# Feed-forward layers as side items of the attention, with the batches in two halves

## The edit

The batches are split into two halves of four (two token tiles of 112). A stage is one layer's attention for one half: four groups, 48 slots. While a stage runs, the feed-forward layer of the stage before it (the other half) and the norm and queries of the stage after it (which belong to that other half again) are put into its slots as further side items; the list gives each a time in slots. They use the same three rotating banks. All their matmuls but one small transpose go through by_columns, in weights of 32 columns, over half the tokens. Gelu and silu are made from tanh in several steps on ScalarE, VectorE and (gelu) GpSimd instead of one ScalarE function. The groups 8 and 12 (LATE) take all their score maxima in an additional slot after the group before them, since their queries come late. The last stage's feed-forward layer runs after all groups. Weights are loaded in pieces tied to the same list.

```diff
-def aux_slots(g):
+def prepare(s, t):
+    plan = [(t, ("aggr", s, 3)), (t + 0.67, ("norm", s, 3)), (t + 1.67, ("turn", s, 3)), (t + 2.67, ("q_norm", s, 0)),
+            (t + 3, ("q_parts", s, 0)), (t + 3.33, ("q_parts", s, 1))]
+    return plan + [(t + 4 + p, ("q_hi", s, p)) for p in range(len(q_pieces(s)))]
+
+def experts(s, t, pace, lag):
...
+    for e in range(E):
+        at_ = max(t + 0.33, first) + pace * e
+        plan += [(at_, ("hidden", s, 2 * e)), (at_ + 0.33, ("hidden", s, 2 * e + 1))]
+        if l != 1:
+            if l == 0:
+                plan.append((at_ + 0.67, ("square", s, e)))
+            plan += [(at_ + (1.67 if l == 0 else 0.67), ("cube", s, e)), (at_ + lag - 0.67, ("gelu", s, e))]
+        down = at_ + lag
+        plan.append((down, ("down", s, e)))
...
+def chain(s):
...
+    plan = [(4.33, ("out", s, 0)), (4.67, ("aggr", s, 0)), (5.33, ("norm", s, 0))]
+    if l == 0:
...
+        for i in range(4 * HT):
+            t = 9.67 + i
+            plan += [(t, ("self_s", s, i)), (t + 1.67, ("self_t", s, i)), (t + 3, ("self_o", s, i))]
...
+        more, end = experts(s, 25.33, 1.8, 3.5)
...
+        more, end = experts(s, 7.33, 2.3, 1.67) if l == 1 else experts(s, 7.33, 2, 2.67)
+    plan += more
+    if s + 2 < STAGES:
+        plan += prepare(s + 2, end + 0.33)
...
+def side_work(g):
...
+    for t, item in chain(g // GS - 1):
+        slot = int(t + 1e-6) - KT * (g % GS)
+        if 0 <= slot < KT:
+            put(slot, int((t + 1e-6) % 1 * 3), item)
+        elif slot >= KT and g % GS == GS - 1:
+            put(KT, BEFORE, item)
+    if late:
+        put(KT, BEFORE, ("qn", g + 1, 0))
+        for n in range(KS * chunks(g + 1)):
+            put(KT, BEFORE, ("S", g + 1, n))
...
```

On TensorE, the items and the main loop:

```diff
+                elif kind == "hidden":
+                    pe.wait_ge(weights_in[e % SLOTS], weights_count(s, e))
+                    for k in range(2):
+                        w = (e % SLOTS) * 1024 + (2 * j + k) * P
+                        last_ = by_columns(ps[:, bk, k * HTOK:(k + 1) * HTOK], weights[:, w:w + P], yT[:, cols])
+                elif kind == "down":
...
+                    for t in range(HT):
+                        for c in range(FC):
+                            w = (i % SLOTS) * 1024 + F + c * D
+                            last_ = by_columns(ps[0:T, bk, t * D:(t + 1) * D], hT[:, i % 2, c, local[t]], weights[:, w:w + D],
+                                               start=c == 0, stop=c == FC - 1)
...
+            scores(0, 0)
+            for g in range(G):
+                for kt, slot in enumerate(side_work(g)):
+                    for item in slot[BEFORE]:
+                        side(item)
+                    if kt + 1 < KT:
+                        scores(g, kt + 1)
+                    elif g + 1 < G and kt == (KT if g + 1 in LATE else KT - 1):
+                        scores(g + 1, 0)
+                    for item in slot[BETWEEN]:
+                        side(item)
+                    if kt < KT and (g or kt):
+                        values(g - (kt == 0), (kt - 1) % KT, 0)
+                    for item in slot[HALFWAY]:
+                        side(item)
+                    if kt < KT and (g or kt):
+                        values(g - (kt == 0), (kt - 1) % KT, 1)
+            values(G - 1, KT - 1, 0)
+            values(G - 1, KT - 1, 1)
+            for item in last():
+                side(item)
```

The gelu, on ScalarE (hidden and cube), GpSimd (square) and VectorE (cube and gelu):

```diff
+                    for k in range(2):
+                        c = 2 * j + k
+                        A(hT[:, e % 2, c, :], ps[:, bk, k * HTOK:(k + 1) * HTOK], ACT.Relu if l == 1 else ACT.Identity,
+                          bias=b1[:, MOE[l], e, c:c + 1]).then_inc(act_step, 1)
...
+                        A(inner[:, i % 2, :], inner[:, i % 2, :], ACT.Tanh, scale=TANH_A * TANH_B).then_inc(act_step, 1)
...
+                        A(inner[:, i % 2, :], u, ACT.Tanh, scale=0.5).then_inc(act_step, 1)
...
+                    TT(inner[:, b, :], u, u, ALU.mult).then_inc(pool_step, 1)
...
+                    STT(inner[:, i % 2, :], inner[:, i % 2, :], 1.0 / TANH_A, u, ALU.add, ALU.mult).then_inc(dve_step, 1)
...
+                    STT(u, inner[:, i % 2, :], 1.0, u, ALU.add, ALU.mult).then_inc(dve_step, 1)
```

## What the kernel has to compute

```python
x = x + _L0_xattn_ref(_layernorm(x), ctx, ctx, ...)   # softmax(Q K^T / sqrt(8)) V, then Wo
x = x + _L0_ffn_ref(_layernorm(x), ...)   # self-attention over 56 tokens, then top-2 of 8 experts, gelu
x = x + _L1_xattn_ref(_layernorm(x), ctx, ctx, mask, ...)
x = x + _L1_ffn_ref(_layernorm(x), ...)   # top-2 of 8 experts, relu
x = x + _L2_xattn_ref(_layernorm(x), ctx, ctx, tri, pad, ...)
x = x + _L2_ffn_ref(_layernorm(x), ...)   # 16 gated experts make q, k, v; causal attention; gated output
x = x + _L3_xattn_ref(_layernorm(x), ctx, ...)
x = x + _L3_ffn_ref(_layernorm(x), ...)   # silu router, top-2 of 8 experts, silu
```

## Baseline

| | before |
|---|---|
| time, median of 3 | 1225.01 us (1224.58 to 1230.62) |
| profiled execution, its own time | 1228.92 us |
| its span | 1227.0 us |
| TensorE (PE) busy | 1081.6 us, 88% |
| VectorE (DVE) busy | 771.1 us, 63% |
| ScalarE (ACT) busy | 612.6 us, 50% |
| GpSimd (POOL) busy | 158.1 us, 13% |
| mean granted clock of TensorE | 0.948 |
| one masked maximum on VectorE (L1236), 112x500 | 674 ns |
| one exponential on ScalarE (L950), 125x896 | 918 ns |

### Profiler output for the unedited kernel

One profiled execution on the slowest core, in us unless ns is written; L12 is line 12 of the kernel. 1 busy time (PEld: TensorE's weight loads), 2 busy tenths in 40 slices (PEclk: granted clock), 3 DMA queues, 4 the chain that ended last, 5 costly groups with the idle time before them and its releaser, 6 DMA issues.

```text
span 1227.0 us, 53451 instructions
## 1 busy us (share of the span) xinstructions
PE 1081.6 (88%) x24224; PEld 824.7 (67%) x24224; DVE 771.1 (63%) x1932; ACT 612.6 (50%) x836; POOL 158.1 (13%) x107
## 2 busy tenths in 40 slices
PE   6799899697987999999797799999976789999798
PEld 2477677475755888788574587877745466777567
DVE  8777775543157777774336687887376577786212
ACT  3576667142325655556232465555601366767432
POOL 5221110310012111100003211110000131210000
PEclk9899999777998999999899899999987899999899
DMA  6533234100211233233222023332320213231011
GB/s 192 146 86 91 85 99 114 38 1 14 87 53 33 74 88 90 76 93 84 54 84 71 32 76 88 85 79 67 92 54 1 77 25 107 75 94 43 2 52 43
DMA packets 32868, 87.16 MB, mean 71 GB/s; under 512 B 8736, under 2 KB 11797, under 8 KB 32514
## 3 DMA queue, kind: packets, MB, share of 16 engines
q1 hardware_dynamic: 32642, 83.75, 24.5%
HBM read 46.62 MB, written 0.23 MB: 38 GB/s over the span
## 4 chain that ended last, share of the span: by engine, by line
PE 59%; issue 19%; DVE 12%; ACT 8%; POOL 1%; DMA 1%; SPq 0%; POOLq 0%; DVEq 0%; ACTq 0%
PE ps L596 32%; PE ps L734 7%; PE ps L829 7%; PE ps L845 7%; ACT khi L929 3%; DVE mx_part L1240 3%; ACT probs L950 3%; DVE klo L1212 2%; DVE masked_scores L1236 2%; PE ps L701 1%; PE ps L801 1%; DVE big L1163 1%; PE ps L877 1%; ACT big L989 1%; PE ps L650 1%
## 5 line engine op out<-in xcount | busy, mean ns | idle before, releaser
L950 ACT ACTIVATE probs<-ps 125x896 f32<-125x896 f32 x384 | 350.0, 918 | 256.6 <-PE ps L596 255.9
L596 PE MATMUL ps<-khi,qn 128*32 128x500 f16 (+1 forms) x2880 | 288.1, 383 | 27.7 <-DVE klo L1212 11.1
L596 PE MATMUL ps<-qb,kq 128*32 128x224 f16 x6144 | 291.4, 262 | 5.0 <-ACT qb L942 4.0
L734 PE MATMUL ps<-probs,v_aug 125*32 125x112 f32 x6144 | 291.2, 260 | 3.2 <-issue 2.3
L1236 DVE CUSTOM_DVE_ANT_0 masked_scores<-ps,mask_q 112x500 f32<-112x500 f32 x384 | 242.2, 674 | 48.7 <-PE ps L596 47.5
L734 PEld LDWEIGHTS ps<-probs,v_aug 125*32 125x32 f32 x6144 | 209.3, 111 | 72.6 <-issue 52.2
L1240 DVE TENSOR_REDUCE mx_part<-ps 128x1 f32<-128x500 f32 x336 | 209.3, 672 | 47.7 <-PE ps L596 47.7
L596 PEld LDWEIGHTS ps<-qb,kq 128*32 128x32 f16 x6144 | 198.6, 98 | 21.7 <-issue 9.4
L596 PE MATMUL ps<-mask_t,id_mask 128*32 128x224 bf16 x3072 | 174.2, 262 | 0.8 <-issue 0.7
L596 PEld LDWEIGHTS ps<-khi,qn 128*32 128x32 f16 (+1 forms) x2880 | 96.0, 95 | 73.0 <-issue 18.5
L1212 DVE SCALAR_TENSOR_TENSOR klo<-ps,xb,khi 128x500 f16<-128x500 f32 x96 | 70.8, 739 | 90.3 <-ACT khi L929 89.1
(11 more groups left out here) (239 smaller groups left out, 1038.1 us busy)
## 6 DMA issues: line engine op xcount, KB each, us to landing
ctxT<-in_ctxT SPq DMA_DIRECT2D x32, 750.0 KB, 4.4
kq<-khi SPq DMA_DIRECT2D x256, 93.8 KB, 2.5
weights<-in_moe SPq DMA_DIRECT2D x24, 512.0 KB, 3.8
kq<-klo SPq DMA_DIRECT2D x128, 93.8 KB, 2.6
xw<-in_xw SPq DMA_DIRECT2D x4, 448.0 KB, 5.0
weights<-in_qkv SPq DMA_DIRECT2D x1, 1536.0 KB, 6.9
mask_u<-in_mask SPq DMA_DIRECT2D x16, 82.0 KB
mask_u<-in_pad SPq DMA_DIRECT2D x16, 82.0 KB
```

Source lines behind the costliest of these rows:

```text
L596: last = mm(out_[m:m + n], weights_[:, m:m + n], moving, start=start, stop=stop)
L734: last = mm(ps[32 * j:32 * j + 32, BANK_PV, r * T:(r + 1) * T], v_aug[0:KK, g % 2, kt, t8, :], probs[0:KK, n % N_PROBS, t8 * T:(t8 + 1) * ...
L950: A(probs[0:KK, n % N_PROBS, :].rearrange("p (a c) -> p a c", a=2), ps[0:KK, 2 * k:2 * k + 2, 0:448], ACT.Exp).then_inc(exp_done, 1)
```

## A guess before measuring

TensorE was taken to bound the kernel everywhere. 37 us before the first attention, 777 attention, 297 moved matmuls, minus 28 filled idling, plus 12 last feed-forward, 20 late groups and 35 new waits: 1150 us, range 1090 to 1210.

## On the chip

New time over old: 1.0588, so slower.

The changed kernel takes 1300.12 us (median of 4, 1298.1 to 1303.23) where the kernel before took 1227.82 us beside it (median of 4): a ratio of 1.0588 [1.0539, 1.0637], 5.9% slower. The profiled execution took 1298.1 us, at a mean granted clock of 0.961 (before 0.948).

A forecast was written before the change was run, and what follows sets the result against it.

The forecast's parts named there:

- TensorE bounds the kernel everywhere: Whole kernel: TensorE sets the pace, busy 720 of 777 us in attention; the change removes only its idling or slow running.
- Moved matmuls at the same price in pieces of 32 columns: Feed-forward matmuls in the attention's slots: cost the same there as at full clock, an estimated 297 us.
- Half of the 57 us that TensorE idles in the attention gets filled: Attention stretches: moved matmuls fill about half of TensorE's 57 us of idling, minus 28 us.
- Two late groups: Two groups whose maxima run ahead of their scores unhidden: about 20 us added.
- New waits and the longer activations: Attention slots: shared PSUM banks, in-order queues, and gelu and silu by tanh on VectorE, ScalarE, GpSimd add about 35 us.
- The last feed-forward, which runs alone: Kernel end: the last half's feed-forward still runs alone, about 12 us over its matmuls.
- The way named to the other side: Some 330 feed-forward items each wait 0.4 us for a bank: 130 us instead of 35, 1245 us; slower overall given 0.11.

## Review

### Why the forecast had the wrong sign

The forecast was 1150 us, from 1225: that the feed-forward matmuls move into the attention's slots and cost there what they cost at full clock. The kernel took 1300.12 us, 150 more. Three costs made it slower than before; but most of the 150 us is a gain that did not come, also where these costs are taken away.

**The main cause of the loss** lies in the two stages that carry layer 0's feed-forward (a self-attention and eight gelu experts). They take 398.5 us, and the same work apart took 352. Three costs more than make it up, and each was measured by taking it away alone: two stage ends in which the next queries come too late for their maxima to be hidden, 30.4 us; the gelu of layer 0 in five steps on three engines, 25.7 us; and expert weights that arrive late, 25.2 us (with most of the loads left out), about 17 of it in the slots of these experts. Without all three the kernel took 1217.70 us, 82.4 us less, which is their sum to 1.1 us, and the two stages took 330.5. The first two come with the change as it is built (the half's own feed-forward is finished only at the end of the stage that hides it, and the one ScalarE function was replaced); the third goes with the order of SyncE's queue, in which twelve key transfers, 9.1 us of issuing, stand ahead of a load at each of the three visible waits. The Trainium skill, in "DMA: Bandwidth & Descriptors", section "Issuing engines are not separate DMA queues", says that issuing from several engines saves only the issue time, which is usually small beside the transfer itself. One issue is smaller than its transfer in this trace too (0.76 us on average, against 2.5 us from the issue of a key transfer to its landing, in the median); but twelve of them add up to more than the 3.7 us in which a load of 512 KB landed after its own issue.

**The step that failed for the gain** was "TensorE bounds the kernel everywhere". It was read from a busy share: 720 of 777 us in the attention. But when one VectorE instruction of 739 ns was taken out of the kernel before (it makes the low part of the keys out of a rotating bank, 96 times), which left TensorE its matmuls, the kernel became 42.9 us faster. So part of the attention's time hung on VectorE, which clears the rotating banks and takes the maxima. It had time left (149 of 209 us busy in the second attention), but its work came late: it goes in program order, VectorE stood 89.1 us before this step until ScalarE had made the high part of the keys, and without the step TensorE's waits for the finished maxima behind it fell from 27.8 to 7.8 us. The change put more work for VectorE (877.4 us busy against 771.1) and more users of the same three banks into these slots. Without the three costs TensorE still idles 157.0 us, more than the 145.4 before, though the stretches between the attentions are filled; by all rows of its waits 101.9 us of that are for VectorE, and before it was 94.6. With the three costs above taken away the kernel was 0.8% faster than before; with VectorE's step taken out of both kernels, it took 1156.1 against 1182.8 us, 2.3% less.

**The terms of the sum.** The forecast held 1040 us of TensorE at work (720 in the attention, 297 moved, 23 at the start) and so 110 us of idling. The profile has 1088.7 and 207.5 us, 49 and 97 more. With the three costs taken away it has 1057.7 and 157.0; with VectorE's key step gone as well 1046.9 and 107.0, near the forecast's 110, of which 55 stood for costs that are left out here. Without the 55 (20 for the late groups and 35 for new waits) the forecast would have been 1095; the kernel without the three costs took 1217.70. So of the 150 us some 123 are gain that did not come, and some 27 are the three costs beyond their terms (the 35 held waits for banks too, so the split is rough).

- *Moved matmuls at the same price in pieces of 32 columns, 297 us:* the price nearly held. By the forecast's own measure, busy time times granted clock, all matmuls together are an estimate of 1025 us at full clock before and 1046 after. What they did not get was full clock throughout: the mean went from 0.948 to 0.961 only, and fell to 0.74 and 0.71 in the two late ends.
- *Half of the 57 us that TensorE idles in the attention gets filled, minus 28:* it did not. Layers 1 and 2 came out level: 304.9 us for layer 1's two stages against 306.5 apart, and 284.9 against 280.5 for layer 2's.
- *Two late groups, 20:* 30.4 us measured.
- *New waits and the longer activations, 35:* far too small. The gelu, which was counted in here, alone cost 25.7 us, and the waits for banks behind VectorE's key and maximum steps rose from 22.1 to 66.0 us. The late weights, 25.2 us, stood in no term.
- *The last feed-forward, which runs alone, 12 over its matmuls:* TensorE idles 16.4 of the 51.2 us behind the last exponential.

**The way named to the other side** (each of some 330 items waits 0.4 us for a bank, 1245 us) had the right mechanism for VectorE, and the waits measured are a third of its size: 44 us more instead of 130, while TensorE's waits for a group's finished maxima fell by 13. By itself it did not make the kernel slower: without the three costs, with such waits still in it, the kernel was 0.8% faster. It took part of the gain, and the three costs made the loss.

What stays open: why 2.3% and not 6% were left with these costs and VectorE's step gone was not taken apart further, nor whether it is the time of VectorE's step or its standing behind ScalarE that counts. A load of the weights from another engine's queue, and the gelu as one ScalarE function, were not tried in the changed kernel.

### What to carry to other kernels

A TensorE that is busy 93% of a stretch is no proof that TensorE sets its pace: before work is moved into such a stretch, take one step away from the engine that clears its banks and see whether the time falls (here by 42.9 of 1225.7 us). Then look at what the move puts in series: what is finished only at the end of the stage that hides it, activations that cross engines, and loads that stand in an in-order queue behind a burst of others. Where several small suspects are left, take each away alone and then all together: that the gains add up shows that they are separate.

### What the runs showed of the hardware

A VectorE instruction that reads two tiles in SBUF slows where GpSimd runs beside it. The same product of 128x896 f32 took 1.08 us in the median and 2.49 us when it started 0.13 us after a GpSimd square of 1.68 us; it ended 0.94 us after the square. One that started 1.10 us into a square took 1.53 us and ended 0.95 us after it. Maxima that VectorE takes from PSUM kept their 0.67 us beside GpSimd. The Trainium skill, in "SBUF — State Buffer", section "SBUF: two separate sides", says that VectorE and GpSimd share a pair of ports, which the one that starts first holds for its whole instruction, against a VectorE instruction with two SBUF inputs too where GpSimd reads SBUF. The trace agrees: by that rule the product would have ended about 1.08 us after the square. How much of the 25.7 us of the gelu is this was not measured by itself.

The granted clock of TensorE fell where it waited often for another engine: its mean was 0.74 and 0.71 in the two late ends, in which it idled 8.7 and 7.6 of 22.6 us, against 0.98 to 0.99 in the three stages after the second of them. It has two levels, 1 (2.4 GHz) and 0.5 (1.2 GHz): in the first late end it was 1.00 from 314 to 320 us, where TensorE was busy 3.9 of 6 us between its waits for the maxima, and 0.50 from 322 to 330 us.
